# A recommendation tower on one core: looked-up tables emptied in pairs, the order of groups and turns, and the share of ScalarE in the one-hot chunks

### What does this kernel compute?

```python
e = jnp.stack([tbl_0[ids[:, 0]], ..., tbl_25[ids[:, 25]]], axis=1)      # 512 x 26 x 128
all_emb = jnp.concatenate([bottom[:, None, :], e], axis=1)
gram = jnp.einsum('bfd,bgd->bfg', all_emb, all_emb)
z = gram[:, triu_i, triu_j]                                             # 27 features, k=1
h = jnp.concatenate([z, bottom], axis=1)
h = jnp.maximum(h @ W_top1 + b_top1, 0.0)                               # 479 -> 512
h = jnp.maximum(h @ W_top2 + b_top2, 0.0)                               # 512 -> 256
y = h @ W_top3                                                          # 256 -> 1
```

### What was edited?

Eight look-ups are grouped in pairs: ScalarE empties two neighbouring PSUM banks with one instruction that writes the two features of a sample side by side, once both are filled. In the list, two look-ups are followed by two of the other fills (bottom vector, groups). The number of one-hot chunks of each table that ScalarE makes becomes 2, 3, 2, 2, 3, 2, 2, 2 for the eight (it was seven times 2, then 1); the late ninth stays at 1. ScalarE's queue starts its load of the first table only after GpSimd's iota. In the last tile the turn and the bias of the tile before are ahead of the first gram round and its layer 2 ahead of the second, and the copy of the last round to `z_hi` is cut into chunks 0 to 2 and 3 to 6, with layer 1 starting on the first part.

```diff
@@ -55,16 +55,21 @@
 GROUPS = [range(i, min(i + PER_FILL, len(GATHERED))) for i in range(0, len(GATHERED), PER_FILL)]
 FILL_BANKS = 4
 
+PAIR = 2
+
 CLASSES = 4
 CLASS = P // CLASSES
 ROUNDS = 2
 Z_CHUNKS = -(-FEATURES // CLASSES)
 
+Z_FIRST = 3
+
 W1_PIECE = 2
 W1_PIECES = -(-Z_CHUNKS // W1_PIECE)
 HALF = P // 2
 
-TWO_BY_SCALAR = (0, 1, 2, 3, 4, 5, 6)
+THREE_BY_SCALAR = (1, 4)
+TWO_BY_SCALAR = (0, 2, 3, 5, 6, 7)
 LOW_PART_AT = 4
 ALTERNATE = (7, 8)
 RAW_BUFFERS = 5
@@ -87,15 +92,18 @@
     last_turns = [("turn", LAST, half) for half in range(2)]
 
     late = ("one_hot", LATE)
-    items = [look_ups[0], ("bottom",)]
-    between = g[0] + g[1][:2]
-    for n, look_up in enumerate(look_ups[1:]):
-        items += [look_up] + between[n:n + 1]
+    between = [("bottom",)] + g[0] + g[1][:2]
+    items = []
+    for n in range(0, len(look_ups), PAIR):
+        items += look_ups[n:n + PAIR] + between[n:n + PAIR]
 
 
     items += [gram[0][0], bottom[0], gram[0][1]] + g[1][2:] + [layer1[0], late]
     for t in range(1, TILES):
-        items += [gram[t][0], turn[t - 1], bias[t - 1], bottom[t], gram[t][1], layer2[t - 1]]
+        if t == LAST:
+            items += [turn[t - 1], bias[t - 1], gram[t][0], bottom[t], layer2[t - 1], gram[t][1]]
+        else:
+            items += [gram[t][0], turn[t - 1], bias[t - 1], bottom[t], gram[t][1], layer2[t - 1]]
         if t == 1:
             items += g[2] + [layer1[1]]
         elif t == 2:
@@ -144,7 +152,8 @@
 
 def by_scalar(n):
 
-    return (CHUNKS - 2, CHUNKS - 1) if n in TWO_BY_SCALAR else (CHUNKS - 1,)
+    count = 3 if n in THREE_BY_SCALAR else 2 if n in TWO_BY_SCALAR else 1
+    return tuple(range(CHUNKS - count, CHUNKS))
 
 
 def by_vector(n):
@@ -212,7 +221,8 @@
         table_lo = sb("table_lo", [P, 2, CHUNKS, D], F32R)
         one_hot = sb("one_hot", [P, 2, CHUNKS, BATCH], F32R)
 
-        fill_ps = [ps(f"fill_ps{i}", [P, BATCH]) for i in range(FILL_BANKS)]
+        fill_all = ps("fill_ps", [P, FILL_BANKS, BATCH])
+        fill_ps = [fill_all[:, i] for i in range(FILL_BANKS)]
         gram_ps = ps("gram_ps", [P, CLASS, CLASS])
         h1_ps = ps("h1_ps", [P, HIDDEN1])
 
@@ -257,6 +267,7 @@
         gram_done = sem("gram_done")
         z_ready = [sem("z_ready_vector"), sem("z_ready_scalar")]
         z_hi_ready = sem("z_hi_ready")
+        z_hi_first_ready = sem("z_hi_first_ready")
         z_lo_ready = sem("z_lo_ready")
         layer1_done = sem("layer1_done")
         h1_ready = [sem("h1_ready_vector"), sem("h1_ready_scalar")]
@@ -570,6 +581,14 @@
                 act.wait_ge(w1_loaded[i], 16)
                 nc.scalar.copy(w1_part(w1_hi, i), raw("w1", i)).then_inc(w1_hi_ready, 1)
 
+            def empty_pair(last, n):
+
+                banks = slice((n + 1 - PAIR) % FILL_BANKS, n % FILL_BANKS + 1)
+                act.wait_ge(filled, n + 1)
+                nc.scalar.copy(feat[:, :, 2 + last - PAIR:2 + last],
+                               fill_all[:, banks].rearrange("d i b -> d b i")).then_inc(emptied[1], PAIR)
+
+            act.wait_ge(iota_ready, 1)
             load_table(act, 0)
             act.wait_ge(row_number_ready, 1)
             nc.scalar.mul(minus_row[:], row_number[:], -1.0).then_inc(minus_row_ready, 1)
@@ -580,7 +599,10 @@
             for item in WORK:
                 if item in FILLS:
                     n = FILLS.index(item)
-                    if emptied_by(n) == 1 or item[0] == "turn":
+                    if item[0] == "one_hot" and item[1] < len(ONE_HOT):
+                        if item[1] % PAIR == PAIR - 1:
+                            empty_pair(item[1], n)
+                    elif emptied_by(n) == 1 or item[0] == "turn":
                         empty_fill(act, 1, n)
                     if item[0] == "one_hot" and item[1] + 2 < len(ONE_HOT):
                         split_table(item[1] + 2)
@@ -596,7 +618,12 @@
                     act.wait_ge(z_ready[1], ROUNDS * t + r + 1)
                     if t >= 2:
                         act.wait_ge(layer1_done, t - 1)
-                    nc.scalar.copy(round_of(z_hi[:, t % 2], r), z[:, :, :, r]).then_inc(z_hi_ready, 1)
+                    if (t, r) == (LAST, ROUNDS - 1):
+                        nc.scalar.copy(round_of(z_hi[:, t % 2], r)[:, 0:Z_FIRST], z[:, 0:Z_FIRST, :, r]).then_inc(z_hi_first_ready, 1)
+                        nc.scalar.copy(round_of(z_hi[:, t % 2], r)[:, Z_FIRST:Z_CHUNKS],
+                                       z[:, Z_FIRST:Z_CHUNKS, :, r]).then_inc(z_hi_ready, 1)
+                    else:
+                        nc.scalar.copy(round_of(z_hi[:, t % 2], r), z[:, :, :, r]).then_inc(z_hi_ready, 1)
                     if t == 0 and r == ROUNDS - 1:
                         split_table(LATE)
                 elif item[0] == "layer1":
@@ -703,8 +730,14 @@
                     pe.wait_ge(w1_lo_ready, W1_PIECES)
                 for bank, columns in layer1_parts(t):
                     into = bank[:, columns]
-                    pe.wait_ge(z_hi_ready, ROUNDS * (t + 1))
+                    if t == LAST:
+                        pe.wait_ge(z_hi_ready, ROUNDS * t + 1)
+                        pe.wait_ge(z_hi_first_ready, 1)
+                    else:
+                        pe.wait_ge(z_hi_ready, ROUNDS * (t + 1))
                     for g in range(Z_CHUNKS):
+                        if t == LAST and g == Z_FIRST:
+                            pe.wait_ge(z_hi_ready, ROUNDS * (t + 1))
                         nc.tensor.matmul(into, z_hi[:, t % 2, g], w1_hi[:, g, columns], start=False, stop=False)
                         nc.tensor.matmul(into, z_hi[:, t % 2, g], w1_lo[:, g, columns], start=False, stop=False)
                     pe.wait_ge(z_lo_ready, ROUNDS * (t + 1))
```

### What did one profiled run look like?

The page is one execution under the profiler, slowest core; times in us unless marked ns, Lnnn a source line. Parts: engine busy times, 40 slices in busy tenths (PEclk is TensorE's granted clock), DMA queues, the critical chain, the costliest instruction groups (busy, mean ns, idle before and its releaser), DMA issues.

```text
span 116.7 us, 3696 instructions
## 1 busy us (share of the span) xinstructions
PE 101.2 (87%) x1533; PEld 81.7 (70%) x1533; DVE 83.8 (72%) x220; ACT 79.1 (68%) x155; POOL 70.7 (61%) x78
## 2 busy tenths in 40 slices
PE   5999999699898979969749999989997796896992
PEld 5999876466585747656648977867766685695981
DVE  2089999999999999876599595970659504768141
ACT  3199799999999999996693776840568303792130
POOL 2367777776777678777777777777777760000000
PEclk9999999999999999999999999999999999999999
DMA  2999999999999651992211222122222110000000
GB/s 37 287 273 300 266 251 238 218 245 242 220 295 376 239 140 45 263 313 59 63 46 45 60 55 53 45 51 66 55 51 66 46 45 22 6 6 8 0 0 1
DMA packets 6766, 14.87 MB, mean 127 GB/s; under 512 B 1943, under 2 KB 2584, under 8 KB 6749
## 3 DMA queue, kind: packets, MB, share of 16 engines
q1 hardware_dynamic: 4354, 9.53, 31.0%
q0 software_dynamic: 2240, 4.59, 15.5%
q10 hardware_dynamic: 154, 0.51, 1.3%
HBM read 14.62 MB, written 0.00 MB: 125 GB/s over the span
## 4 chain that ended last, share of the span: by engine, by line
PE 39%; ACT 31%; issue 11%; DVE 10%; POOL 4%; DMA 2%; DVEq 0%; POOLq 0%; ACTq 0%
ACT feat L412 9%; DVE z L440 9%; PE gram_ps L679 7%; ACT distance L563 6%; ACT table_hi L555 5%; PE h_ps L749 4%; PE h_ps L708 4%; ACT one_hot L566 4%; PE h_ps L747 4%; PE h_ps L709 3%; PE h_ps L712 3%; POOL rows_sb L383 3%; ACT z_hi L599 2%; ACT w_hi L571 2%; DMA rows_sb<-tbl,ids_sb 2%
## 5 line engine op out<-in xcount | busy, mean ns | idle before, releaser
L383 POOL DMA_INDIRECT rows_sb<-tbl,ids_sb x70 | 69.9, 998 | 24.5 <-issue 20.1
L477 DVE TENSOR_SCALAR_CACHE_REDUCE one_hot<-ids_spread_sb,row_number 125x512 fp32r<-125x512 int32 (+1 forms) x50 | 33.4, 729 | 4.4 <-DMA ids_spread_sb<-ids_by_table 4.4
L660 PE MATMUL fill_ps<-one_hot,table_hi 125*128 125x512 f32 (+1 forms) x72 | 21.1, 409 | 3.4 <-DVE one_hot L477 3.4
L440 DVE COPY z<-gram_ps 27x112 f32<-27x112 f32 x64 | 16.8, 262 | 5.8 <-PE gram_ps L679 5.0
L440 ACT COPY z<-gram_ps 27x112 f32<-27x112 f32 x64 | 15.4, 241 | 7.4 <-PE gram_ps L679 6.7
L412 ACT COPY feat<-fill_ps 128x512 f32<-128x512 f32 (+2 forms) x24 | 18.9, 841 | 2.2 <-PE fill_ps L642 1.4
L660 PEld LDWEIGHTS fill_ps<-one_hot,table_hi 125*128 125x128 f32 x72 | 12.0, 188 | 9.3 <-DVE one_hot L477 7.8
L664 PE MATMUL fill_ps<-one_hot,table_lo 125*128 125x512 f32 (+1 forms) x72 | 17.1, 379 | 0.0
L679 PEld LDWEIGHTS gram_ps<-feat 128*27 128x27 f32 x1024 | 10.8, 104 | 6.9 <-issue 5.4
L679 PE MATMUL gram_ps<-feat 128*27 128x27 f32 x1024 | 13.0, 193 | 2.6 <-ACT feat L412 1.6
L664 PEld LDWEIGHTS fill_ps<-one_hot,table_lo 125*128 125x128 f32 x72 | 13.0, 188 | 2.8 <-DVE table_lo L487 0.2
(11 more groups left out here) (65 smaller groups left out, 126.9 us busy)
## 6 DMA issues: line engine op xcount, KB each, us to landing
raw_sb<-tbl SPq DMA_DIRECT2D x7, 448.0 KB
ids_spread_sb<-ids_by_table SPq DMA_DIRECT2D x9, 256.0 KB, 8.5
rows_sb<-tbl,ids_sb POOLq DMA_INDIRECT x70, 5.6
raw_sb<-w SPq DMA_DIRECT2D x2, 512.0 KB, 5.4
h<-w SPq DMA_DIRECT2D x1, 512.0 KB, 7.5
w_sb<-w SPq DMA_DIRECT2D x1, 512.0 KB
raw_sb<-tbl ACTq DMA_DIRECT2D x1, 448.0 KB
h<-tbl SPq DMA_DIRECT2D x1, 448.0 KB
```

Source lines behind the costliest of these rows:

```text
L383: pool.indirect_dma_start(rows_sb[:, t % 2, i, :], None, tables[f], bass.IndirectOffsetOnAxis(ap=ids_sb[:, t, f:f + 1], axis=0),).then_inc ...
L440: last = copy_on(engine)(dst, src.rearrange("f s g -> f g s"))
L477: nc.vector.tensor_scalar(chunk, ids_looked_up(n), this_row, 0.0, ALU.is_equal, ALU.add, accum_out=hits[0:SPREAD, n, c:c + 1]).then_inc(on ...
L660: nc.tensor.matmul(into, table_hi[0:SPREAD, m % 2, c], one_hot_chunk(m, c), start=(c == 0), stop=False)
```

### How fast was the old version?

| | |
|---|---|
| median of three executions | 119.04 us (118.61 to 120.49) |
| profiled execution: its own time, and its span | 118.58 us, 116.7 us |
| TensorE busy | 101.2 us (87%) |
| VectorE busy | 83.8 us (72%) |
| ScalarE busy | 79.1 us (68%) |
| GpSimd busy | 70.7 us (61%), from 4.87 us to 95.75 us |
| first gram matmul starts | 51.48 us |
| one-hot chunk on VectorE (L477) | 729 ns mean |
| one-hot chunk on ScalarE (L563 and L566) | 713 and 710 ns mean |
| low part of a table on VectorE (L487) | 1227 ns mean |
| granted TensorE clock | 1.00 in every stretch but the last (0.98) |

### What was expected?

The prediction took GpSimd's chain of 70 gathers to bound the kernel: 119.04 us, less 1.0 for earlier gathers and 0.25 for the cut high part, gives 117.8 us, range 116.5 to 119.4 us.

### Did it help?

Change in run time: +3.2%.

The changed kernel took 122.36 us (median of five executions, 121.11 to 122.87) against 119.04 us: ratio 1.0315, 95% interval 1.0266 to 1.0365. The ratios leave out executions more than 1.5% above the fastest of the same kernel; here these are mostly ones in which TensorE's clock was lower, so the ratios can hide part of what the clock costs, and medians of all executions are given too.

What follows compares the result with a forecast made beforehand.

Steps and rivals of the forecast that it cites:

- The gathers set the end: GpSimd's chain of 70 gathers, not the look-ups, sets the end; TensorE waits for gathers 1.47 and 0.38 us late on.
- The looked-up tables come 1.5 us earlier, since a pair copy saves 1.1 us: Look-ups: pair copy about 1.3 us, four save ScalarE 4.4 us; first gram perhaps 1.5 us earlier, by itself worth nothing.
- The gathers start 1.0 us earlier and end so: Start: table 0's load waits for the iota, so ids land 1.0 us earlier and the whole gather chain with them.
- The last tile gains 0.25 us: the order even, the cut copy 0.25: Tail: reordering delays gram rounds 0.3 to 0.5 us, clears 0.6 us of turning; cut high part saves layer 1 0.25 us.
- The way to the other side: Look-ups: pair copy costs as much as two, ScalarE gets 4.3 us more; about 121.8 us; slower by over 2%: 0.06.

### Why was the prediction wrong?

It forecast 117.8 us (116.5 to 119.4), a small gain. The kernel took 122.36 us. Two steps failed. The looked-up tables were to bring the first gram 1.5 us earlier; it came 2.36 us later. And the sum had no term for TensorE's clock, which it took to stay at full speed; it fell to half for three stretches of some 3.4 us.

**Main cause of the outcome: TensorE's granted clock, which falls to half more often because of two parts of the change: the fuller queue of ScalarE ahead of the pair copies, and the new order of the last tile (on average 2.6 steps of lower clock an execution in place of 0.35, at 1.09 us each).** Every execution carries its mean granted clock, and these come in steps of about 0.015, which is what a stretch of some 3.4 us at half clock makes of a span of 120 us (one of 7 us makes two steps). Within one kernel each step goes with 1.09 us, fitted over all executions. By kernel, with the mean time against that of the kernel before on the same chip:

| kernel | executions | with no, one, more steps | steps, mean | mean time |
|---|---|---|---|---|
| kernel before | 51 | 33, 18, 0 | 0.35 | |
| only the wait for the iota added | 10 | 7, 3, 0 | 0.30 | +0.3 us |
| only the pairs added | 4 | 1, 3, 0 | 0.75 | +1.5 |
| pairs and three more chunks on ScalarE | 11 | 0, 9, 2 | 1.27 | +1.6 |
| only the new last tile | 11 | 1, 7, 3 | 1.18 | +0.9 |
| whole change with the old last tile | 10 | 0, 7, 3 | 1.40 | +1.5 |
| whole change | 9 | 0, 1, 8 | 2.56 | +2.9 and +2.2 (two chips) |
| whole change, last wait filled | 11 | 0, 6, 5 | 1.55 | +1.2 |
| whole change, first and last wait filled | 4 | 0, 3, 1 | 1.50 | +1.8 |
| whole change, one chunk moved to the next table | 4 | 0, 0, 4 | 2.50 | +2.8 |

A wait is filled by eight transposes of the identity that TensorE makes ahead of that layer 1. None of the 49 executions with the three more chunks was without a step, and only one of the eleven with the new last tile alone, against 33 of 51 of the kernel before. The whole change has 2.2 steps more than the kernel before, about 2.4 us, of a difference of the means of 2.9 us (121.56 against 118.63). On the second chip alone it is 1.6 steps, about 1.8 of 2.2 us. Some 0.5 us is left for the late front by itself. That it costs little is seen with the old last tile put back into the whole change: there the first gram was 2.2 us late too, but the end only 0.71 us, with one step, as the waits for gathers went away. Only with the pairs alone does the clock explain little: 0.3 steps more, but 1.5 us, and there the last gather started 1.26 us later (four executions). How large the loss comes out depends on how often the clock falls: the whole change took 122.36 us (median) on the first chip and 120.75 us on the second, ratio 1.0167.

What TensorE did before it fell: in the eleven profiled executions it fell at all seven waits of 2.5 us or more, all of them for a pair copy (twice before the wait was over, and then for 7 us); at none of the five of 2.29 to 2.38 us and at one of the five of 1.84 to 1.90 us for such a copy; behind four of the ten unfilled waits of 1.8 to 2.1 us ahead of the first layer 1; behind two of the four waits of 1.9 us ahead of the last layer 1, and behind none of the five of 1.16 us that the old order leaves there, nor of the three that were filled with transposes. So the length of the wait alone does not say whether it falls. The wait ahead of the first layer 1 is not the work of the change: it is 2.05 us in the kernel before too, and that the clock fell behind it in the profiled execution of the changed kernel cannot be put down to the change.

The step of 1.09 us is a correlation over executions, and the clock is not all that varies: the kernel before at a clock of 1.00 took 117.5 to 119.5 us. By their times alone the runs with filled waits (120.24 and 120.10 us against 120.75) do not settle it; the stretches at half clock inside layer 1 of the profiled executions, which took 1.42 and 1.45 us longer than before, show the cost directly. That the clock falls at a wait agrees with the Trainium skill, "TensorE: Matmul & The Clock Gate", section "HAM oscillation — how this bites in real kernels", by which a wait for data lets TensorE fall to half clock and the work behind it starts cold. That the same wait does it in one execution and not in another is not explained by a row here; the same page, Part 1, calls the activity window free-running and, for the start of a kernel, its outcome variable from run to run.

Point by point:

- *The gathers set the end.* Right for the kernel before in so far as TensorE waited 1.47 and 0.38 us for them; the most that earlier gathers could give back was thus 1.85 us. In the changed kernel it waits for none: TensorE's own work, late and partly at half clock, sets the end.
- *The looked-up tables come 1.5 us earlier, since a pair copy saves 1.1 us.* This step failed. The copy was priced rightly (1.38 to 1.42 us, against 1.3 forecast and 2.4 for two). But with the pairs alone the first gram came 0.26 us later, because VectorE, at 5.1 us a table and busy without a gap, sets the pace; the chunks taken from it put it 1.00 us later still, because they stand in ScalarE's queue ahead of the pair copies, which TensorE needs for its next banks (its waits for them rose from 2.3 to 5.5 us; a stretch at half clock lies in there too, and its share is open); and the wait for the iota another 1.10 us (53.84 us against 52.74 without it; 0.94 and 1.43 us in two other pairs of kernels), because table 0 lands 1 us later (its high part starts at 6.84 us in place of 5.89) on an engine with little slack. These are differences of single executions, and add up to 2.36 us by construction; in another execution of the whole change the first gram came at 55.48 us. I had counted ScalarE's time as a total and not asked what a copy waits for in its queue.
- *The gathers start 1.0 us earlier and end so.* They started 2.1 us earlier and the last one started 0.5 us later, as the 70 took 2.6 us longer. With the wait for the iota alone they did end 1.04 us earlier, and the time was 119.05 against 118.73 us, ratio 0.994: no gain that the times show, as the first gram came 1.43 us later. So this term of the sum, 1.0 us, was worth about nothing even by itself.
- *The last tile gains 0.25 us: the order even, the cut copy 0.25.* It gained 0.76 us up to the start of the last layer 1, 0.65 of it by the order (the second round's copies start 4.78 us after the gram in place of 5.43) and 0.11 by the cut copy. But TensorE then had nothing left to do for 1.94 us in place of 1.16, and in the profiled execution the clock fell in the layer behind, for 1.45 us. Alone on the kernel before this part was even by the ratio (0.9978, 0.9923 to 1.0033) and 0.9 us slower by the means of all executions. Undone in the changed kernel it took the ratio from 1.0315 to 1.0114, on another chip. That points to a loss, but the repeat of the changed kernel at 1.0167 leaves open how much of it is this part and how much is chance.
- *The way to the other side.* I named slowness by a pair copy that costs as much as two, 121.8 us. The time came near, the mechanism did not: the copy was cheap.
- *The clock.* The prediction had none of it. The kernel before showed 1.00 in nearly every stretch of its one profiled execution, and I took it for given, while the change made TensorE wait for pair copies in lumps of 1 to 4 us.

### What carries over to other kernels?

Merging two copies lengthens the time for which the buffers are held: the copy waits for the second producer, and then for all that stands ahead of it in its engine's queue. Ask of each merged instruction what it stands behind, not only what it saves. And where TensorE has just enough work, moving work out of a gap makes the gap longer: a reordering that wins 0.8 us can lose 1.4 us to the clock. So look at the granted clock of several executions before and after.

### What did the runs show of the hardware that was not expected?

- The granted clock differs between executions of one kernel on one chip, with times that follow: with only the last tile changed the kernel took 117.52 us at 1.00 and 120.88 to 121.25 us at 0.971. The clock is not all of it: with only the wait for the iota added, seven executions at 1.00 took 117.67 to 119.61 us.
- A pair copy of 128x1024 with both features of a sample side by side took 1.39 to 1.42 us, a single one of 128x512 with a stride of 27 numbers 1.22 us: writing two neighbours costs little more than one.
- ScalarE's first table load was issued 0.41 us later, and the small load of the ids landed 2.1 us earlier (first gather at 2.78 against 4.87 us).
- The 70 gathers took from 69.9 to 73.3 us in the kernels here. Most single ones took 0.94 us, some up to 1.99 us (up to 1.83 us in the kernel before). What lengthens them was not tried.
